# A two-layer vision tower: ScalarE copies and expansions, split attention weights, another gate order, two images' last four heads in one scores product

### What does this kernel compute?

```python
h = concat(cls_tok, patches @ W_proj + b_proj)
# layer 0
q, k, v = layernorm(h) @ w_qkv + b_qkv          # q and k are rotated by position
h = h + softmax(q @ k.T / 4) @ v @ w_proj + b_proj
h = h + (gelu(t @ w1[e] + b1[e]) @ w2[e] + b2[e])   # t = layernorm(h); e: the best of 4 experts
# layer 1
q, k, v = layernorm(h) @ w_qkv
h = h + softmax(q @ k.T / 4, keys within 6 rows) @ v @ w_proj + b_proj
n = layernorm(h); t = n * rsqrt(mean(n * n) + eps) * scale
g = t @ gate_w.T + gate_b                        # the 4 best of 16 experts, weights by softmax
out = n + sum_e gate[e] * (swiglu(t @ w1[e] + b1[e]) @ w2[e] + b2[e])
```

### Which lines change?

- Layer 1's threefold copies move from DVE to ACT, ahead of ACT's key blocks. Layer 0's `kb_b` moves from POOL to ACT (a product with a column of a new table `rest_head`); layer 1's stays on POOL.
- `k_b`, `kb_b` and `qz_b` get 128 rows: rows 64 to 127 hold the keys of the next image, so one product with `qz_b` covers two images. A group of three images needs two such products, a group of two needs one.
- The first attention's weights are split into `hi` and `lo` in three parts, with only the first ahead of the first normalization.
- Layer 0 makes one pair of values before the queries and three after them.
- The last normalization forms `rstd` in one step after the three `factor` steps. PE gets two stand-in products after each of two turned tiles there, and 16 in place of 12 before the first turn.
- The turn of the gate scores stands between the halves of the first up product, the first `glu` stands inside `find_gates`, and POOL's sum of `h` and `y` waits for the gates.

```diff
         r_att_raw = region(ATT0_N * 4)
         qz_a = keep("qz_a", [P, IMAGES, STACK])
...
+            by_chunk = ap[:, 0:2 * ATT0_CHUNK].rearrange("p (c x) -> p c x", c=2)
+            return by_chunk[:, :, 0:QK0_KEYS] if part == 0 else by_chunk[:, :, QK0_KEYS:]
         def features(lo, size):
@@ -327,7 +336,7 @@
...
-                for k, (lo, hi) in enumerate(PARTS):
-                    if stage == 3:
+                if stage == 3:
+                    for k, (lo, hi) in enumerate(PARTS):
                         pool.wait_ge(spread2_ready, k + 1)
                         pool.tensor_tensor(factor[:, lo:hi], spread2[:, lo:hi], minus_half[:, lo:hi], ALU.pow).then_inc(factor_ready, 1)
+                    pool.wait_ge(spread_ready, len(PARTS) * (stage + 1))
+                    pool.tensor_tensor(rstd[:], spread[:], minus_half[:], ALU.pow).then_inc(rstd_ready, len(PARTS))
+                    return
+                for k, (lo, hi) in enumerate(PARTS):
                     pool.wait_ge(spread_ready, len(PARTS) * stage + k + 1)
                     pool.tensor_tensor(rstd[:, lo:hi], spread[:, lo:hi], minus_half[:, lo:hi], ALU.pow).then_inc(rstd_ready, 1)
...
-            def keys_rest(layer):
-
-                s = A[layer]
-                pool.wait_ge(s["k_ready"], 2)
+            def keys_rest():
+
+                s = A[1]
+                pool.wait_ge(s["k_ready"], 4)
                 for b in range(0, IMAGES, HALF_IMAGES):
                     kk = k_b[:, b * SEQ:(b + HALF_IMAGES) * SEQ].rearrange("p (b k) -> p b k", k=SEQ)
                     pool.tensor_tensor(
                         kb_b[:, b:b + HALF_IMAGES, :, :],
-                        kk.unsqueeze(2).broadcast_to([REST, HALF_IMAGES, HEADS_B, SEQ]),
-                        cut(ce, EARLY_AT, "head")[0:REST, 0:HEADS_B].unsqueeze(1).unsqueeze(3)
-                        .broadcast_to([REST, HALF_IMAGES, HEADS_B, SEQ]),
-                        ALU.mult).then_inc(s["keys_pool"], 1)
+                        kk.unsqueeze(2).broadcast_to([P, HALF_IMAGES, HEADS_B, SEQ]),
+                        rest_head[:].unsqueeze(1).unsqueeze(3).broadcast_to([P, HALF_IMAGES, HEADS_B, SEQ]),
+                        ALU.mult).then_inc(s["keys_rest"], 1)
...
+            head = cut(ce, EARLY_AT, "head")
+            pool.tensor_tensor(rest_head[:], head[:, 0:HEADS_B], head[:, HEADS_B:HEADS_A], ALU.add).then_inc(ones_ready, 1)
...
-            keys_rest(0)
...
             pool.wait_ge(y_ready, TILES)
+            pool.wait_ge(gt_lo, 2)
             pool.tensor_tensor(h[:], h[:], y[:], ALU.add).then_inc(h_biased, 1)
...
                         if t == hi - 1:
                             first.then_inc(turned, 1)
                         rest = pe.transpose(ps[0:REST, bank + 2, at:at + m], n[0:m, t, P:EMBED], ident[0:m, 0:m])
+                        if stage == 3 and t in (1, 2):
+                            stay_busy(BUSY_BETWEEN)
                     rest.then_inc(turned, 1)
...
-                pe.wait_ge(att_lo_ready, layer + 1)
...
                 if layer == 0:
-                    for pair in range(len(VALUE_BANKS)):
-                        make_values(pair)
+                    pe.wait_ge(att_lo_ready, 3)
+                    make_values(0)
                 for hf in range(2):
                     for u in range(first_q, units):
                         queries_keys(u, hf).then_inc(s["q_done"], 1)
-                if layer:
-                    for pair in range(len(VALUE_BANKS)):
-                        make_values(pair)
+                for pair in range(0 if layer else 1, len(VALUE_BANKS)):
+                    make_values(pair)
...
-                        pe.wait_ge(s["q_ready"], 6 + 2 * hf)
+                        pe.wait_ge(s["q_ready"], 8 + 2 * hf)
                         pe.wait_ge(s["keys_act"], HEADS_A * (1 + hf))
-                        pe.wait_ge(s["keys_pool"], 1 + hf)
+                        pe.wait_ge(s["keys_rest"], 1 + hf)
                     if g == 1:
-                        pe.wait_ge(s["q_ready"], 8)
+                        pe.wait_ge(s["q_ready"], 10)
...
                     for j, b in enumerate(group):
-                        last = j == len(group) - 1
                         mm(ps[0:m, bank, 0:HEADS_A * SEQ], qz_a[:, b, 0:m],
-                           kb_a[:, b, :, :].rearrange("p h k -> p (h k)"), not layer and j == 0, last)
+                           kb_a[:, b, :, :].rearrange("p h k -> p (h k)"), not layer and j == 0, j == len(group) - 1)
+                    for j in range(0, len(group), 2):
+                        b = group[j]
                         done = mm(ps[0:m, bank, HEADS_A * SEQ:HEADS * SEQ], qz_b[:, b, 0:m],
-                                  kb_b[:, b, :, :].rearrange("p h k -> p (h k)"), False, last)
+                                  kb_b[:, b, :, :].rearrange("p h k -> p (h k)"), False, j + 2 >= len(group))
                     done.then_inc(s["s_done"], 1)
...
-                up1_unit(p, u, 3, glu_done)
-
-                if unit == 0:
-                    turn_scores(1, EXPERTS1, gate1_done)
-                elif unit == 2:
+                up1_unit(p, u, 3, glu_done, (lambda: turn_scores(1, EXPERTS1, gate1_done)) if unit == 0 else None)
+
+                if unit == 2:
                     pe.wait_ge(gt_lo, 2)
                     broadcast_gate(p, 0, 0)
...
                 s = A[layer]
-                if layer == 0:
-                    act.wait_ge(att_lo_ready, 1)
                 load_table(ACT.Exp)
-                if layer == 0:
-                    act.wait_ge(x_lo_ready, 4)
-                    for k in range(3):
-                        copy(*three_times(k)).then_inc(s["x_thrice"], 1)
-                act.wait_ge(s["k_ready"], 1)
-                for k in range(2 * HEADS_A):
-                    hf, hd = divmod(k, HEADS_A)
-                    images = slice(hf * HALF_IMAGES, (hf + 1) * HALF_IMAGES)
-                    act.activation(kb_a[:, images, hd, :], k_a[:, hf * HALF:(hf + 1) * HALF].rearrange("p (b k) -> p b k", k=SEQ),
-                                   ACT.Copy, scale=ce[:, EARLY_AT["head"][0] + hd:EARLY_AT["head"][0] + hd + 1]).then_inc(s["keys_act"], 1)
+                act.wait_ge(x_lo_ready, 4 * (2 * layer + 1))
+                for k in range(3):
+                    copy(*three_times(k)).then_inc(s["x_thrice"], 1)
+                for hf in range(2):
+                    images, cols = slice(hf * HALF_IMAGES, (hf + 1) * HALF_IMAGES), slice(hf * HALF, (hf + 1) * HALF)
+                    act.wait_ge(s["k_ready"], 1)
+                    for hd in range(HEADS_A):
+                        at = EARLY_AT["head"][0] + hd
+                        act.activation(kb_a[:, images, hd, :], k_a[:, cols].rearrange("p (b k) -> p b k", k=SEQ),
+                                       ACT.Copy, scale=ce[:, at:at + 1]).then_inc(s["keys_act"], 1)
+                    if layer == 0:
+                        act.wait_ge(ones_ready, 2)
+                        act.wait_ge(s["k_ready"], 4)
+                        for hd in range(HEADS_B):
+                            last = act.activation(kb_b[:, images, hd, :], k_b[:, cols].rearrange("p (b k) -> p b k", k=SEQ),
+                                                  ACT.Copy, scale=rest_head[:, hd:hd + 1])
+                        last.then_inc(s["keys_rest"], 1)
...
-            copy(a0[:, 0, :], a0_raw[:]).then_inc(att_hi_ready, 1)
+            for part in range(3):
+                copy(a0_part(a0[:, 0, :], part), a0_part(a0_raw[:], part)).then_inc(att_hi_ready, 1)
...
+            def rest_parts(hf):
+
+                b0 = hf * HALF_IMAGES
+                for rows, j, count in ((slice(0, REST), 0, 3), (slice(REST, P), 1, 3), (slice(0, REST), 2, 2)):
+                    at = b0 + (0 if j == 1 else j)
+                    dst = qz_b[rows, at:at + TRIO * (count - 1) + 1:TRIO, j * SEQ:(j + 1) * SEQ]
+                    yield dst, (lambda ap, first=j, count=count: ap.rearrange("p (b k) -> p b k", k=SEQ)
+                                [:, first:first + TRIO * (count - 1) + 1:TRIO, :])
...
-                    tt(k_b[:], turn1[REST:P, :], turn2[REST:P, :], add).then_inc(s["k_ready"], 1)
+                    tt(k_b[0:REST, :], turn1[REST:P, :], turn2[REST:P, :], add).then_inc(s["k_ready"], 1)
+                    tt(k_b[REST:P, 0:TOKENS - SEQ], turn1[REST:P, SEQ:], turn2[REST:P, SEQ:], add).then_inc(s["k_ready"], 1)
+                    dve.memset(k_b[REST:P, TOKENS - SEQ:], 0.0).then_inc(s["k_ready"], 1)
                     for hf in range(2):
-                        for b, g, e in ((hf * 8, 2, 3), (hf * 8 + 6, 1, 2)):
-                            tt(diagonal(qz_b, b, g, e), place(turn1[0:REST, :], b, g, e), place(turn2[0:REST, :], b, g, e), add
-                               ).then_inc(s["q_ready"], 1)
-
-                    dve.wait_ge(s["q_ready"], 4)
+                        cols = slice(hf * HALF, (hf + 1) * HALF)
```

(73 more changed lines are left out.)

### Where does the old version spend its time?

One profiled execution on the slowest core, in us unless ns is written; L12 is line 12 of the kernel. 1 busy time (PEld: TensorE's weight loads), 2 busy tenths in 40 slices (PEclk: granted clock), 3 DMA queues, 4 the chain that ended last, 5 costly groups with the idle time before them and its releaser, 6 DMA issues.

```text
span 351.0 us, 6336 instructions
## 1 busy us (share of the span) xinstructions
PE 327.9 (93%) x2545; PEld 293.5 (84%) x2545; DVE 231.6 (66%) x472; ACT 149.2 (43%) x276; POOL 130.2 (37%) x138
## 2 busy tenths in 40 slices
PE   8979799998999999999299999897999999999995
PEld 8969576696999999997277559685999999999995
DVE  4677954576967677657825346956666677776665
ACT  5539212224222222214601123258665666667661
POOL 4241687513400827004850230420517457361000
PEclk9978999999999999999679999989999999999999
DMA  7990454302007170003120600003152733701001
GB/s 266 398 380 4 133 197 171 130 3 91 0 2 277 41 247 2 2 0 125 50 74 2 247 2 0 2 0 114 69 181 68 249 116 133 247 9 63 0 2 53
DMA packets 9101, 36.38 MB, mean 104 GB/s; under 512 B 928, under 2 KB 1648, under 8 KB 8432
## 3 DMA queue, kind: packets, MB, share of 16 engines
q1 hardware_dynamic: 5536, 21.03, 16.8%
q0 software_dynamic: 3536, 14.95, 12.0%
HBM read 35.52 MB, written 0.45 MB: 103 GB/s over the span
## 4 chain that ended last, share of the span: by engine, by line
PE 71%; DVE 15%; ACT 4%; issue 3%; DMA 2%; POOL 2%; SPq 1%; DVEq 0%; ACTq 0%; POOLq 0%
PE ps L563 68%; DMA a_raw<-in_att 2%; PE ps L694 2%; POOL rstd L423 1%; DVE n L1182 1%; DVE hid_lo L1140 1%; DVE stats L1152 1%; DVE qz_b L1140 1%; PE ps L725 1%; ACT gate_bc L952 1%; DVE hid L1140 1%; DVE prod L1512 1%; DVE thrice_lo L1334 1%; DVE h L1140 1%; ACT hid_hi L952 1%
## 5 line engine op out<-in xcount | busy, mean ns | idle before, releaser
L447 POOL TENSOR_TENSOR f<-f_raw,f 128x386 fp32r<-128x386 f32 (+2 forms) x76 | 77.4, 1047 | 59.4 <-DMA f<-in_ffn 59.4
L563 PE MATMUL ps<-x_hi,f 128*128 128x296 f32 x288 | 64.8, 306 | 2.5 <-ACT act L1085 2.2
L563 PE MATMUL ps<-x_rest,f 128*128 128x296 f32 x288 | 62.8, 299 | 0.0
L563 PE MATMUL ps<-f,hid_hi 128*128 128x192 f32 (+1 forms) x480 | 60.4, 269 | 0.5 <-DVE hid_lo L1140 0.4
L1140 DVE TENSOR_TENSOR hid_lo<-hid,hid_hi 128x592 fp32r<-128x592 f32 (+1 forms) x49 | 41.3, 846 | 27.6 <-ACT hid_hi L952 26.9
L563 PEld LDWEIGHTS ps<-f,hid_hi 128*128 128x128 f32 (+1 forms) x480 | 56.7, 183 | 1.0 <-DVE hid_lo L1140 0.6
L563 PEld LDWEIGHTS ps<-x_hi,f 128*128 128x128 f32 x288 | 46.3, 191 | 3.8 <-issue 3.2
L563 PEld LDWEIGHTS ps<-x_rest,f 128*128 128x128 f32 x288 | 46.8, 189 | 0.0
L563 PE MATMUL ps<-x_lo,f 128*128 128x296 f32 x144 | 43.1, 299 | 0.0
L1040 ACT ACTIVATE hid<-ps,cl 128x592 f32<-128x592 f32 x24 | 18.1, 754 | 49.5 <-PE ps L563 48.5
L563 PE MATMUL ps<-f,hid_lo 128*128 128x192 f32 (+1 forms) x240 | 36.0, 270 | 0.0
(11 more groups left out here) (164 smaller groups left out, 584.5 us busy)
## 6 DMA issues: line engine op xcount, KB each, us to landing
f_raw<-in_ffn SPq DMA_DIRECT2D x8, 769.0 KB, 4.1
f<-in_ffn POOLq DMA_DIRECT2D x8, 769.0 KB, 6.0
f_raw<-in_ffn SPq DMA_DIRECT2D x4, 1344.0 KB, 6.3
f<-in_ffn POOLq DMA_DIRECT2D x4, 1344.0 KB, 7.5
f_raw<-in_ffn SPq DMA_DIRECT2D x8, 288.0 KB, 5.4
f<-in_ffn POOLq DMA_DIRECT2D x8, 288.0 KB, 5.9
px_raw<-in_x SPq DMA_DIRECT2D x6, 296.0 KB, 5.1
a_raw<-in_att SPq DMA_DIRECT2D x1, 1152.0 KB, 8.1
```

Source lines behind the costliest of these rows:

```text
L447: last = pool.tensor_tensor(lo[:, at:to], raw[:, at:to], hi[:, at:to].bitcast(F32), ALU.subtract)
L563: return pe.matmul(o, lhs, rhs, start=start, stop=stop, skip_group_check=True)
```

### What were the times without the change?

| | |
|---|---|
| time, median of 3 runs | 351.66 us (348.61 to 354.74) |
| the profiled execution: time / span | 352.81 us / 351.0 us |
| PE busy | 327.9 us (93%) |
| PE's weight loads | 293.5 us (84%) |
| DVE busy | 231.6 us (66%) |
| ACT busy | 149.2 us (43%) |
| POOL busy | 130.2 us (37%) |
| chain of waits: PE / DVE / ACT / POOL | 71% / 15% / 4% / 2% |
| mean granted clock of TensorE | 0.97 of 2.4 GHz |

### Did it help?

Faster: a run takes 6.3% less time than it did.

The changed kernel takes 328.44 us (median of 4 runs, 327.41 to 329.41); the kernel before, over its 4 runs, 350.25 us. The ratio is 0.9365, with an interval of 0.9276 to 0.9454: faster by 6.4%. The profiled execution took 329.41 us, its span is 327.6 us, 23.4 us under the 351.0 us of before.

A forecast was written before the change was run, and what follows sets the result against it. The prediction took PE to bound the kernel in the two attention layers, idle or at the low clock only around the scores. Its terms summed to 19.6 us, to 332; allowing for failed clock gains it said 333.5 us, range 327 to 341.

The forecast's parts named there:

- Scores: Scores of both attention layers: 12 fewer last-four-heads products at 0.43 us each on PE's path, 5.2 us.
- Second attention: Layer 1: copies on ACT let PE resume 4.4 us sooner; if the shorter wait keeps 2.4 GHz, about 2.5 us more.
- First attention: Layer 0: earlier first normalization, more stand-in products holding the clock, POOL no longer beside DVE's qz_b writes: 4.5 us.
- Last normalization and gates: Last normalization and gates: fewer POOL steps in the way, earlier turn of the scores, clock held: about 3 us.
- The strongest way to a slower kernel: A gap before a scores stretch drops the clock to 1.2 GHz for some 30 us: near 360 us; slower chance 0.02.

### Why was the prediction right, and what its sum had wrong?

The prediction gave 333.5 us, range 327 to 341; 328.44 us was measured. Direction and size held, but part of that is luck: the errors of its terms went both ways. With the scores at the 14.3 us that they brought and the other terms as forecast, the sum is 28.7 us and the time 323 us, outside the range.

**The main cause of the measured gain was none of its terms: in the scores PE no longer changes between weights of 128 rows and of 64 rows.** The two scores stages gave 14.36 of the 23.4 us by which the profiled execution got shorter, and 11.3 of them hang on the row count. The last-four-heads products had 64 rows and stood between products of 128. With nothing but the scores products put back the kernel took 342.3 us; with those same products in the same number and order, but read on 128 rows with zeros in the upper half, 331.0 us. In the traces of these two kernels the scores stages shrink by 11.28 us together (34.43 to 28.80 and 38.34 to 32.69). Alternating, a group of three images has six changes of row count and a group of two has four: 32 a layer, 64 in all, so 11.28 / 64 = 0.176 us each. The kernel before with only its order changed has 40 changes fewer and its stages got 7.02 us shorter: 7.02 / 40 = 0.176 us again. In the rows, a change goes with a weight load that starts together with its product (both at 51.44) and not ahead of it (48.67 for 48.92). The Trainium skill, "TensorEngine Tiling (Array Packing)", section "Key Properties", says that changing the tiling mode drains TensorE. A cost at every change fits that; that these products on 64 rows are in another tiling mode, and that the cost is a drain, no run here shows. In layer 1 each group still begins with a product on 37 rows, for the mask. It stands there in every kernel here, so no run shows what it costs.

**The term "Scores" (5.2 us forecast, for fewer products) was mis-sized.** It took 0.43 us for each of twelve products that fall away, and left the others as they were. The 0.43 us from one start to the next held the product and one change of row count, and the product with `qz_a` after it paid for the change back (0.68 us where 0.50 was enough). The twelve products themselves, going from one for each image on 128 rows to the packed form, are worth 2.99 us (61.49 to 58.50 us for both stages), 0.25 us each. The term measured 14.3 us: 11.3 from the rows, 3.0 from the number. The hint was in the trace of before: a product of 148 columns took 0.43 us and one of 296 columns 0.68. So 148 columns more cost 0.25 us, and 0.18 us of each product had to be something else than columns.

**Second attention, 6.9 us forecast (4.4 for the earlier copies, 2.5 for the clock), 5.4 measured in the profiled execution.** The first part was right: counted from the end of the first scores stage, PE resumed 4.39 us sooner, and with the copies back on DVE the span grew by 5.9 us. The second part, that the shorter wait keeps 2.4 GHz, came in some executions and not in others. In the profiled one PE waited 2.1 us, and from 159.5 to 162.3 its products ran at 1.2 GHz; the values took 6.08 us against 7.07, so 1.0 us of the 2.5 came. In the run with alternating products on 128 rows, whose code in this stretch is the same, PE waited 2.1 us as well, the clock held and the values took 4.45 us (158.62 to 163.07): 2.6 us won, the 2.5 of the forecast. Windows of the changed kernel and of that run (length, busy time by engine, granted clock, DMA share, GB/s):

```profile
159.00:163.00 4.00, 4.00 (x27) 4.00 (x26) 1.12 (x2) 4.00 (x11) 2.69 (x3) 0.57 0.26 54
...
158.00:163.00 5.00, 4.38 (x41) 4.14 (x41) 2.84 (x9) 5.00 (x12) 4.01 (x4) 1.00 0.19 27
```

**First attention, 4.5 us forecast, 4.2 measured.** The forecast let the longer run of stand-in products eat part of the earlier start; it ate all of it. The stand-ins ahead of the first turn of the first normalization (16 in place of 12) filled PE until 21.28 us, where the first turn stood at 21.11 before, though its tile was written 1.9 us sooner (from 18.67, 20.58 before). So the earlier normalization gave nothing by itself: the first key product went from 23.45 to 23.29 us. The other 4.0 us lie between that product and the first of the scores. There the clock held, as the forecast had it (0.54 between 23 and 30 us before, 1.00 after), and DVE's `qz_b` writes took 1.57 us where they took 5.45 beside POOL; no run takes these two apart. ACT's four more expansions ended at 34.7 us, ahead of the first scores product at 36.42.

**Last normalization and gates, about 3 us forecast, -0.5 measured for the stretch.** This term was oversized, and part of the -0.5 is the clock. The stretch has a point that compares well: PE waits 1.98 us for `act` in both kernels and then resumes. Counted from the first sum (219.52 before, 195.58 after), that came 0.64 us sooner; with these edits alone undone, 0.51 us later than with them (25.87 us for 25.36). So the edits won about 0.5 us of the 3. Behind that point the products of the profiled execution ran at 1.2 GHz for almost 3 us (a granted clock of 0.50 from 220.8 to 224), those of before at 2.4 GHz, and the stretch lost the 0.64 us and 0.54 more. In the run with these edits undone they ran at 1.2 GHz too (106.6 us from there to the end, 106.7 with the edits, 105.5 before). Timeline of both, the product that resumes:

```profile
245.52 0.53 PE L563 MATMUL ps<-x_hi,f 128*128 128x296 f32 x2 [1.98 <-ACT act L1085]
...
220.94 0.83 PE L577 MATMUL ps<-x_hi,f 128*128 128x296 f32 x2 [1.98 <-ACT act L1105]
```

Single steps got more than 0.5 us sooner, and the rows show where that went, though no run takes the pieces apart. The clock held through the gate products, but `shift` now waits for a single `rstd` step of 1.22 us that runs after all `factor` steps, and it stands ahead of `x_lo` on DVE: `x_lo` starts 7.17 us after the first sum, 6.68 before. The gates were ready 2.5 us sooner on DVE, but PE waited 0.9 us for the first `glu`, which had moved behind steps of `find_gates`. POOL's sum moved off DVE's `pick` copy (1.24 us before, 0.17 now) onto its first `prod`, which took 2.62 us in place of 0.78. Timeline of the changed kernel, the last two:

```profile
214.90 2.45 POOL L560 TENSOR_TENSOR h<-h,y 128x960 f32<-128x960 f32 x1 [12.27 <-DVE gate_t L1160]
...
215.36 2.62 DVE L1555 SCALAR_TENSOR_TENSOR prod<-act,lin 128x592 f32<-128x592 f32 x1
```

The strongest way to a slower kernel, a low clock through a whole scores stage, did not come: the granted clock was 1.00 in both.

### What carries over to other kernels?

Price a PE product by the distance from its start to the next one, and compare that with the same shape among its like: what is over comes from its neighbours. Where products on 64 rows stand between products on 128, fill them with zeros or with another unit's rows to 128, or at least put them side by side. Extra zero rows cost nothing here (0.25 us a product either way), each change cost 0.176 us. A term of a sum that says "fewer steps ahead" needs the next thing that the engine will wait for: near the gates the gates came 2.5 us sooner and PE resumed 0.5 us sooner. And before a stretch is judged by its length, compare its granted clock: here it moved single stretches by 1 to 2 us between executions.

### What did the runs show that was not expected?

- A change between weights of 128 and of 64 rows cost PE 0.176 us, the same from two pairs of kernels.
- Products with `qz_b` on 128 rows, half of them zero, take 0.25 us where those on 64 rows took 0.43 between products of 128.
- A wait of 2.1 us in the second attention was followed by about 3 us at 1.2 GHz in the profiled execution of the changed kernel, and the values took 6.08 us. In the run with alternating products on 128 rows the same wait was followed by 2.4 GHz, the values took 4.45 us, and the mean clock of the execution was 0.999. In other executions of the changed kernel the mean granted clock was 0.993 and not 0.988, and they took 327.4 us in place of 329.4.
- A DVE copy of 1776 elements a row took 2.95 us when it began beside a POOL multiplication that still ran for 2.0 us, and 1.0 us without.
